# The gated MLP's first product, made for two units of 128 tokens at once in odd iterations, as three products of halved floats

## The chip, the core and the metric

The kernel runs on one core of one Trainium2 chip. The metric is the device time of one execution in microseconds; 3 runs of the kernel before gave a median of 1954.19 us (1948.88 to 1954.39). The engines are PE (matrix products), DVE, ACT and POOL (element-wise work), and SP, which only issues DMAs. Each engine takes its own instructions strictly in the order of the program and waits for semaphores that other engines count up.

## The reference

Two independent layers are computed on 4096 tokens of width 256, and then joined:

```python
# mixer: gated linear attention, 16 heads of 32, causal, decay masks for 8 heads
vp = ln(x) @ W_in; v, p = split(vp); q = softmax(ln(x) @ Wq + bq); k = softmax(ln(x) @ Wk + bk)
s = ln(silu(p) * attend(q, smear(k), v) @ W_out)
# two layers of local attention and a gated MLP, 8 heads of 64, windows of 128
for l in range(2):
    q, k, v = split(shift_token(x) @ wqkv[l])           # 256 -> 1536
    x = x + local_attention(rotary(l2norm(q)), rotary(l2norm(k)), v) @ wo[l]
    h = layernorm(shift_token(x)) * ln_g[l] + ln_b[l]
    h = h @ w1[l] + b1[l]                                # 256 -> 2 * 682
    a, g = split(h)
    x = x + (a * gelu(g)) @ w2[l] + b2[l]                # 682 -> 256
out = x_in + silu(x) * s
```

The change concerns `h @ w1 + b1`, the gate, and the second product around them.

## The kernel before, in words

The tokens are cut into 32 windows of 128. A unit is one window of one of the two layers, so there are 64 units. One iteration of the program works on several streams at once: unit `u` is projected (q, k, v, rotary), the unit before it, `a`, goes through local attention and the out projection, the one before that, `m`, goes through the MLP. The mixer runs beside them with one window in two iterations: `one` (its q, k, v products, softmaxes, key smear, scores) in odd iterations, `two` (gate, sums over the state, out product) in even ones. From the second layer on, a finishing stream `f` makes silu and the joining product. The same `body(i)` is written out by hand once for each engine (DVE from line 1318, PE from line 1720, ACT from 867, POOL from 661, SP from 540); what stands earlier in a body is issued earlier. Nothing is reordered at run time, so a wait holds back all that follows on that engine.

The MLP of one unit has 12 blocks of 128 hidden columns: 6 for values and 6 for gates (`HC` = 6; the last of each has only 42 columns that are not zero). PE turns the normalised rows `h_n` (2 transposes), ACT scales and copies them to `hT_n` (line 907), and PE makes each block with two fp32 products of 128x128 by 128 tokens (`hidden`, line 1525 through the helper `mm`): 24 products for each unit, in every iteration. In the trace one fp32 product stands as two matmul records. ACT makes the gelus (lines 944 and 846), DVE multiplies value and gate (lines 1279 and 1132), and PE adds up six fp32 products of `hid` with W2 (`mlp_out`). DVE adds the residual (line 1501).

Other products are already made from halves: a float is split into a high part, rounded to the matmul's short format (type fp32r), and the rest; `mm3` makes low by high, high by low and high by high, each one record. The query, key and value projections (512 columns of tokens or weights) and the out projection (12 products with 256 columns, line 1530 `bank<-wo_s,oT`) are made so. The low part of an activation is made by DVE there (`low_out`, `low_turned`, `low_x`).

What sets the order around the change, in an odd iteration: on PE, scores of the attention, the q projection, scores again, the mixer's q and k, the k projection, the transposes of `h_n`, transposes of the probabilities, the mixer's v, then `first_gates` (the first 4 gate blocks), the attention's product with v (`att_values`), 4 value blocks, and so on. On POOL: the mixer's subtraction of the row maxima (`sub`, line 702, waits for DVE's `qk_max`, line 1373), then four rotary products `rot_other` (line 713), then the key smear, and later a power for the norms (`root`, line 663).

Of the kernel before, what the change touches and what calls it, by code (L numbers as in the profile page):

```python
# [57 lines left out]
TAIL = HID - (HC - 1) * P  # L58

# [113 lines left out]
def build(nc, x_d, in_w, in_b, q_w, q_b, k_w, k_b, out_w, out_b, W_in, W_out, Wq, bq, Wk, bk,  # L173
# [9 lines left out]
    with ExitStack() as ctx:  # L183
# [15 lines left out]
        def tab(name):  # L199
# [20 lines left out]
        w1_s = sb("w1_s", [P, DC, 2 * HIDP])  # L220
# [28 lines left out]
        gate = sb("gate", [P, ME])  # L249
# [14 lines left out]
        go = sb("go", [P, MG * P])  # L264
# [9 lines left out]
        s_out = sb("s_out", [P, D])  # L274
# [11 lines left out]
        v_loc = sb("v_loc", [P, 2, E])  # L286
        qT = sb("qT", [P, 2, HP, P])
# [3 lines left out]
        x_res = xn  # L291
        prob = sb("prob", [P, H, 2 * P])
# [3 lines left out]
        pT = sb("pT", [P, 2, 4, P])  # L296
        oT = sb("oT", [P, 2, HP, P])
        x1 = sb("x1", [P, 2, D])
        x1_shift = sb("x1_shift", [P, 2, P])
        x1b = sb("x1b", [P, 2, D])  # L300

# [4 lines left out]
        h_n = sb("h_n", [P, D])  # L306

        rows_in, rows_mlp = h_n[0:IN_ROWS, 0:P], h_n[32:32 + ROWS - IN_ROWS, 0:P]
        hT_n = sb("hT_n", [P, DC, P])
        gel = sb("gel", [P, HC, P])  # L310
        hid = sb("hid", [P, HC, P])
        x2 = sb("x2", [P, D])
# [6 lines left out]
        y_tanh = gel[:, 0:2, :].rearrange("p a b -> p (a b)")  # L319
# [36 lines left out]
        mlp_pe = Steps(sem("mlp_pe"), "ht g0 a0 ga w2")  # L356
        mlp_act = Steps(sem("mlp_act"), "ht g0 ga")
        mlp_dve = Steps(sem("mlp_dve"), "a0 ga x2")
        rows_norm = Steps(sem("rows_norm"), "stat aggr var hn")
        mlp_pool = Steps(sem("mlp_pool"), "rstd")  # L360
# [31 lines left out]
        setup_act = Steps(sem("setup_act"), "q_0 kv_0 scale smear in_h mix_h wo_0 q_1 kv_1 wo_1")  # L392
        setup_dve = Steps(sem("setup_dve"), "rscale rneg rcopy q_0 kv_0 cols spread smear1 smear2 keep smear3 keep2 eps "
                          "in_l mix_l bias half mlp_cols wo_0 q_1 kv_1 wo_1")
# [9 lines left out]
        W1_DMAS = 2  # L404
# [4 lines left out]
        POOL_SETUP = 6  # L409
# [11 lines left out]
        def iterations(eng, body):  # L421

            edge = 4
# [9 lines left out]
            for i in range(UNITS, UNITS + 3):  # L433
                body(Unit(i // 2, i % 2, i))
# [14 lines left out]

        def following(i):  # L450

            n = i.back(-1)
            return streams(n)[0], linear(n)[0]

        def streams(i):

            return (i if i.low < UNITS else None,
                    i.back(1) if 1 <= i.low < UNITS + 1 else None,
                    i.back(2) if 2 <= i.low < UNITS + 2 else None,
                    i.back(3) if i.low >= NW + 3 else None)  # L460
# [3 lines left out]
        def _(sp):  # L464
# [12 lines left out]
            def load_w1(l):  # L477
                w1_v = w1[l].rearrange("(c p) (a n) -> p c a n", p=P, a=2)
                w1_t = w1_s[:, :, :].rearrange("p c (a n) -> p c a n", a=2)
                for a in range(2):  # L480
                    sp.dma_start(w1_t[:, :, a, 0:HID], w1_v[:, :, a, :]).then_inc(w1_loaded, 16)
# [36 lines left out]
            for l in range(LAYERS):  # L518
                for a in range(2):
# [5 lines left out]
                    sp.dma_start(rows_mlp[at + HC - 1:at + HC, 0:TAIL], v[full:HID].unsqueeze(0))\  # L525
# [14 lines left out]
            def body(i):  # L540
                proj, att_u, mlp_u, fin = streams(i)
                mix, _, y = linear(i)
                if 2 <= i.low + 1 < NW:
# [5 lines left out]
                elif i.low + 1 < UNITS and i.low + 1 >= NW:  # L549
# [3 lines left out]
                    sp.wait_ge(x2_stored, 16 * (window(n).number() + 1))  # L553
# [41 lines left out]
                if mlp_u is not None and layer(mlp_u) == 1:  # L595

                    w = window(mlp_u)
# [11 lines left out]
                if mlp_u is not None and mlp_u.low == NW - 1:  # L609
                    sp.wait_ge(mlp_pe.sem, mlp_pe.at("ga", mlp_u))  # L610
                    load_w1(1)
# [3 lines left out]
                if att_u is not None:  # L615

                    a, p = att_u, att_u.parity
                    sp.wait_ge(att_dve.sem, att_dve.at("x1", a))
                    for first, last in SHIFTS:
                        sp.dma_start(x1_shift[first + 1:last + 1, p, :], x1[first:last, p, P:D])\  # L620
                          .then_inc(shifted[p], 16)
                    if a.back(1).exists():
                        sp.wait_ge(rows_norm.sem, rows_norm.at("hn", a.back(1)))
                    if a.low + 1 < UNITS:
                        last = zero_row if a.low == NW - 1 else x1[P - 1:P, p, P:D]
                        sp.dma_start(x1_shift[0:1, 1 - p, :], last).then_inc(shifted[1 - p], 16)
# [1272 lines left out]
```

## Time and profile before

| | |
|---|---|
| median of 3 runs | 1954.19 us (1948.88 to 1954.39) |
| the profiled execution, span from first to last instruction | 1947.0 us |
| PE busy | 1897.5 us, 97% of the span, 15178 matmuls |
| DVE busy | 1734.0 us, 89% |
| ACT busy | 1220.0 us, 63% |
| POOL busy | 1060.6 us, 54% |
| granted TensorE clock, mean | 0.998 of full speed |

The span has no time of its own beside it in the results; it lies 7.2 us below the median of the runs. After the start, odd and even iterations take turns, and each kind has the same length again and again within a layer. A busy share says how long an engine had an instruction in work, not that this instruction was the one that everybody waited for; that is read from the order in time and from the waits.

### The profile page before, as it was taken

Reading aid. Unit: us, or ns where it says so; the run is one execution under the profiler, and the core shown is the slowest. Engines: PE = TensorE matmul, PEld = TensorE weight load, DVE = VectorE, ACT = ScalarE, POOL = GpSimd, SP = SyncE. Lnnn points to the kernel's source line nnn. Section 1 sums busy time; section 2 is a strip of 40 time slices with the busy share of each in tenths; the row PEclk is TensorE's granted clock in tenths of the full one; section 3 lists DMA queues with packets and bytes.
Section 4 is the critical chain, followed back from the end, with each engine's and each line's share of the span. In section 5 each row is a group of like instructions: output and inputs, shape, how many; then the busy total and the mean of one; then the engine's idle time right before and its main releaser. Section 6 shows DMA issues by size and latency. Waiting matters only on the chain.

```text
span 1947.0 us, 49031 instructions
## 1 busy us (share of the span) xinstructions
PE 1897.5 (97%) x15178; PEld 1634.0 (84%) x15178; DVE 1734.0 (89%) x5212; ACT 1220.0 (63%) x2926; POOL 1060.6 (54%) x1004
## 2 busy tenths in 40 slices
PE   5899999999999999999999999999999999999998
PEld 3788888888888888888788888888888888888887
DVE  6999899998899998899888899999899898999896
ACT  4565665666656666656666567666566666666664
POOL 3565655655556656556454565564554554564552
PEclk9999999999999999999999999999999999999999
DMA  5001000010000000000211111111111111111101
GB/s 205 24 28 31 22 27 27 24 32 25 27 24 26 28 30 23 26 30 22 66 63 44 44 34 43 35 32 30 40 35 40 38 32 30 40 35 35 41 24 34
DMA packets 81152, 72.76 MB, mean 37 GB/s; under 512 B 13484, under 2 KB 74344, under 8 KB 81096
## 3 DMA queue, kind: packets, MB, share of 16 engines
q1 hardware_dynamic: 81096, 72.05, 12.0%
q8 instruction: 31, 0.51, 0.1%
q14 instruction: 25, 0.20, 0.0%
HBM read 42.64 MB, written 16.78 MB: 31 GB/s over the span
## 4 chain that ended last, share of the span: by engine, by line
PE 63%; DVE 15%; issue 10%; ACT 5%; POOL 5%; DVEq 1%; DMA 1%; SPq 0%; POOLq 0%; ACTq 0%
PE bank L1525 37%; PE bank L1530 15%; PE bank L1537 9%; PE bank L1572 2%; POOL mix_work L727 2%; DVE prob L1048 1%; DVE rot L1447 1%; POOL k_carry L723 1%; DVE mix_work L1112 1%; DVE prob L1067 1%; ACT prob L824 1%; DVE mix_work L1111 1%; DVE hid L1279 1%; ACT prob L833 1%; ACT rot L912 1%
## 5 line engine op out<-in xcount | busy, mean ns | idle before, releaser
L1525 PE MATMUL bank<-hT_n,w_s 128*128 128x128 f32 x3072 | 399.6, 280 | 1.1 <-ACT hT_n L907 0.9
L1525 PEld LDWEIGHTS bank<-hT_n,w_s 128*128 128x128 f32 x3072 | 367.0, 191 | 28.6 <-issue 21.4
L824 ACT ACTIVATE prob<-prob,row_min 128x256 f32<-128x256 f32 x512 | 256.7, 504 | 177.6 <-DVE row_min L1048 176.1
L1530 PE MATMUL bank<-wqkv_s,xT 128*128 128x512 f32 x1152 | 316.3, 410 | 5.1 <-DVE xT L1248 1.9
L663 POOL TENSOR_TENSOR inv_norm<-sq_clip,half_neg 128x8 f32<-128x8 f32 x128 | 273.3, 2136 | 52.1 <-DVE sq_clip L1310 52.0
L1530 PEld LDWEIGHTS bank<-wqkv_s,xT 128*128 128x128 f32 x1152 | 205.9, 190 | 53.3 <-DVE wqkv_s L1225 3.7
L713 POOL TENSOR_TENSOR rot_other<-raw,rot_t 128x256 f32<-128x256 f32 x256 | 197.2, 800 | 82.4 <-ACT raw L793 82.4
L1048 DVE CUSTOM_DVE_ANT_0 prob<-bank,table,inv_norm 128x256 f32<-128x256 f32 x512 | 226.3, 479 | 3.2 <-issue 2.8
L1525 PE MATMUL bank<-w_s,hid 128*128 128x256 f32 x768 | 200.0, 384 | 0.0
L1067 DVE TENSOR_SCALAR prob<-prob,row_inv 128x256 f32<-128x256 f32 x384 | 159.0, 456 | 6.8
L793 ACT ACTIVATE pT<-bank 128x512 f32<-128x512 f32 x256 | 139.9, 607 | 30.2 <-PE bank L1537 30.1
L1537 PE MATMUL bank<-table,prob 128*128 128x128 f32 x1024 | 144.6, 274 | 1.5 <-DVE prob L1067 1.5
L1525 PEld LDWEIGHTS bank<-w_s,hid 128*128 128x128 f32 x768 | 131.2, 190 | 14.1 <-DVE hid L1279 0.2
L1572 PEld LDWEIGHTS bank<-kT,qT 64*128 64x128 f32 x1536 | 99.5, 186 | 49.4 <-issue 31.7
L1525 PE MATMUL bank<-pT,v_loc 128*64 128x128 f32 x2048 | 140.1, 279 | 0.8 <-ACT pT L793 0.7
L793 ACT ACTIVATE oT<-bank 128x256 fp32r<-128x256 f32 x128 | 50.3, 393 | 131.2 <-PE bank L1525 131.2
L1572 PE MATMUL bank<-kT,qT 64*128 64x256 f32 x1536 | 125.7, 296 | 4.0 <-DVE row_min L1048 3.6
L663 POOL TENSOR_TENSOR small_h<-small_h,half_neg 128x1 f32<-128x1 f32 x64 | 35.5, 555 | 171.9 <-DVE small_h L1292 171.9
L1537 PEld LDWEIGHTS bank<-table,prob 128*128 128x128 f32 x1024 | 119.9, 143 | 6.8 <-DVE prob L1067 2.0
L1525 PE MATMUL bank<-v_mix,mix_work 128*128 128x33 f32 x1024 | 124.8, 266 | 0.0
L1525 PEld LDWEIGHTS bank<-v_mix,mix_work 128*128 128x128 f32 x1024 | 124.5, 191 | 0.0
L1525 PEld LDWEIGHTS bank<-pT,v_loc 128*64 128x64 f32 x2048 | 109.2, 136 | 16.6 <-ACT pT L793 1.6
(180 smaller groups left out, 4314.4 us busy)
## 6 DMA issues: line engine op xcount, KB each, us to landing
k_prev<-k_carry SPq DMA_DIRECT2D x32, 224.0 KB, 2.5
x_s<-in_L_attn_x SPq DMA_DIRECT2D x32, 128.0 KB, 2.1
rot_s<-in_rotary SPq DMA_DIRECT2D x64, 64.0 KB, 2.0
rows_normalised<-xh SPq DMA_DIRECT2D x32, 128.0 KB, 1.7
y_n<-rows_normalised SPq DMA_DIRECT2D x32, 128.0 KB, 2.1
x_between_layers<-x SPq DMA_DIRECT2D x32, 128.0 KB, 1.7
s_between_passes<-s_out SPq DMA_DIRECT2D x32, 128.0 KB, 1.7
x_s<-x_between_layers SPq DMA_DIRECT2D x32, 128.0 KB, 2.1
```

The costliest lines, as they stand in the source:

```text
L663: return pool.tensor_tensor(out, in_, half_neg[:, 0:w], ALU.pow)
L713: ins = pool.tensor_tensor(o5[:, a, :, s, :], r5[:, a, :, 1 - s, :], rot_t[:, 2 + a, s, :].unsqueeze(1).to_broadcast([P, H, HD // 2]), ALU ...
L723: pool.tensor_tensor(k_carry[:, :].rearrange("p (h d) -> p h d", d=MD), k_h, k_smear[:, :].unsqueeze(2).to_broadcast([P, MH, MD]), ALU.mul ...
L727: pool.tensor_tensor(k_h, k_h, k_keep[:, :].unsqueeze(2).to_broadcast([P, MH, MD]), ALU.mult).then_inc(mix_pool.done("kkeep"), 1)
L793: return act.activation(out, in_, ACT.Copy)
L824: ins = act.activation(prob[:, h, :], prob[:, h, :], ACT.Exp, bias=row_min[:, c:c + 1], scale=-1.0, accum_out=row_sum[:, c:c + 1])
L1048: ins = dve.tensor_tensor_reduce(prob[:, h, :], b[:, j * 2 * P:(j + 1) * 2 * P], mask, inv_norm[:, a.parity, h:h + 1], 3e38, ALU.add, ALU.min,
L1067: ins = dve.tensor_scalar(prob[:, h, :], prob[:, h, :], row_inv[:, c:c + 1], None, ALU.mult)
L1525: return pe.matmul(out, lhsT, rhs, start=first, stop=last)
L1530: ins = pe.matmul(out, halved(left[:, a]), halved(right[:, b]), start=first and n == 0, stop=last and n == 2)
L1537: ins = pe.transpose(out[:, j * P:(j + 1) * P], part, ident)
L1572: ins = pe.matmul(banks[s][:, j * 2 * P:(j + 1) * 2 * P], halved(qT[rows, lo_q, h // 2, :]), halved(kT[rows, lo_k, h // 2, :, :].rearrange ...
```

## The change

Two units make a pair. All of the first product of a pair is made in one odd iteration (`hidden_pair`), one iteration after the second unit's out projection; the second product of both units is made in the even iteration that follows (`out_pair`). So an odd iteration holds 66 products of `mm3` with 256 columns of tokens (11 blocks, 2 chunks, 3 products) and no product with W2, an even one holds 12 products with W2 and no first product. The two tails of 42 columns, of values and of gates, share one block, which makes 11 blocks for 12. The stream `f` comes two iterations later, and the program has two iterations more at its end.

W1 is split into halves once in each layer, on ACT and DVE, at the end of iterations 2 and 34. The normalised rows of a pair are turned with 4 transposes; ACT writes the high part (2 instructions of 128x256) and the whole value (2 more); POOL makes the low part in `low_hidden`, between the q half and the k half of `rot_other`. PE's `gates(p, 0)` waits for it. The gates and values then go in three rounds over two banks. In PE's odd body the transposes of the rows come before `att_turn("a0")`, `gates(p, 0)` before `att_values("a")`, `values(p, 1)` before `turn_q`, `gates(p, 2)` between `out_projection` and `turn_k`, `values(p, 2)` before `mix_scores`. On ACT `gates(p, 2)` stands after the copy of `kT_mix` and ahead of the copy of `kT`; on DVE `gated(p, 2)` stands after `norm2` and ahead of `decay_scores(one, 2)`. Memory is shared anew (gate and `go` with the turned rows, gelus with a part of `mix_work`, `pT` with `qT`, `oT` with `prob`, `x2` with `x1b`, `s_out` with `y_n`).

```diff
+        gel = mix_work[:, 2 * ME:4 * ME].rearrange("p (r s t) -> p r s t", r=2, s=2)
+        with nc.sbuf_tensor("hT", [P, 2, DC, PAIR], F32) as hT:
+            pass
+        gate_go = sb("gate_go", [P, 2 * ME])
+        hT_full = gate_go[:, 2 * PAIR:4 * PAIR].rearrange("p (c t) -> p c t", c=DC)
...
-            edge = 4
+            edge = 6
...
-            for i in range(UNITS, UNITS + 3):
+            for i in range(UNITS, UNITS + 5):
...
+        def pair_of(i):
+            n = (i.low - 3) // 2 if i.c == 1 else (i.low - 4) // 2
+            return Chunk(i.k - 2 + i.c, n) if 0 <= n < PAIRS else None
...
                 if proj is not None:
                     u = proj
-                    pool.wait_ge(proj_act.sem, proj_act.at("k", u))
                     pool.wait_ge(proj_pool.sem, proj_pool.at("table", u))
...
                     for a in range(2):
+                        pool.wait_ge(proj_act.sem, proj_act.at("qk"[a], u))
+                        if a == 1 and p is not None and i.c == 1:
+                            low_hidden(p)
                         for s in range(2):
                             ins = pool.tensor_tensor(o5[:, a, :, s, :], r5[:, a, :, 1 - s, :],
...
+            def low_hidden(p):
+                pool.wait_ge(mlp_act.sem, mlp_act.at("ht", p))
+                pool.tensor_tensor(halved(hT[:, 1]), hT_full, hT[:, 0], ALU.subtract).then_inc(mlp_pool.done("hl"), 1)
...
+            def turned_hidden(p):
+                act.wait_ge(mlp_pe.sem, mlp_pe.at("ht", p))
...
+                for c in range(DC):
+                    act.activation(halved(hT[:, 0, c, :]), mlp_bank[1][:, c * PAIR:(c + 1) * PAIR], ACT.Identity,
+                                   bias=offset[:, c:c + 1], scale=gain[:, c:c + 1])
+                for c in range(DC):
+                    ins = act.activation(hT_full[:, c, :], mlp_bank[1][:, c * PAIR:(c + 1) * PAIR], ACT.Identity,
+                                         bias=offset[:, c:c + 1], scale=gain[:, c:c + 1])
+                ins.then_inc(mlp_act.done("ht"), 1)
...
+                if p is not None and i.c == 1:
+                    gates(p, 2)
...
+            def gated(p, r):
+                bias = b1_cols(pair_layer(p))
+                dve.wait_ge(mlp_pe.sem, mlp_pe.at(f"a{r}", p))
+                dve.wait_ge(mlp_act.sem, mlp_act.at(f"g{r}", p))
+                for s in range(2):
...
+                if i.low in W1_CUT:
+                    cut_w1(W1_CUT[i.low])
+                if p is not None and i.c == 1:
+                    gated(p, 2)
                 if one is not None:
+                    if p is not None:
+                        dve.wait_ge(mlp_dve.sem, mlp_dve.at("a2", p))
                     decay_scores(one, 2)
...
+            def hidden(b, at, col):
+                for c in range(DC):
+                    ins = mm3(b[:, at * PAIR:(at + 1) * PAIR], w1_s[:, :, c, col:col + P], hT[:, :, c, :],
+                              c == 0, c == DC - 1)
+                return ins
+            def gates(p, r, y):
+                if r == 0:
...
+                    pe.wait_ge(mlp_pool.sem, mlp_pool.at("hl", p))
...
+                else:
+                    pe.wait_ge(mlp_act.sem, mlp_act.at(f"g{r - 1}", p))
+                for s in range(2):
+                    j = 2 * r + s
+                    ins = hidden(mlp_bank[0], s, GATES + j * P if j < HB else LAST)
+                ins.then_inc(mlp_pe.done(f"g{r}"), 1)
...
+                if hidden_pair is not None:
+                    turn_hidden(p)
...
-                if m is not None:
-                    first_gates(m)
+                if hidden_pair is not None:
+                    gates(p, 0, y)
+                if out_pair is not None:
+                    mlp_out(p, 0, 0, 2)
...
+                if hidden_pair is not None:
+                    values(p, 1)
...
+                if hidden_pair is not None:
+                    gates(p, 2, y)
+                if out_pair is not None:
+                    mlp_out(p, 1, 0, 2)
...
+                if hidden_pair is not None:
+                    values(p, 2)
```

## Rows read from the trace of the kernel before

**Rows 1.** Stretches of one odd and one even iteration, first and second layer.
```profile
core 0: us, PE busy (x) PEld busy (x) DVE busy (x) ACT busy (x) POOL busy (x), PEclk, DMA share, GB/s
811.08:839.05 27.97, 27.92 (x234) 23.65 (x233) 25.53 (x77) 18.62 (x48) 18.27 (x19) 1.00 0.09 28
839.05:870.50 31.45, 30.96 (x245) 27.24 (x244) 28.37 (x91) 18.80 (x44) 15.65 (x15) 1.00 0.08 25
1406.64:1434.94 28.30, 28.25 (x234) 23.73 (x233) 26.05 (x73) 19.08 (x47) 18.47 (x17) 1.00 0.13 41
1434.94:1465.63 30.69, 30.65 (x243) 27.22 (x242) 27.54 (x85) 18.97 (x46) 14.08 (x12) 1.00 0.11 31
```

**Rows 2.** Timeline, PE, odd iteration: start us, us, line, operands, count, [idle before].
```profile
811.08 0.98 PE L1572 MATMUL bank<-kT,qT 64*128 64x256 f32 x12
...
821.26 1.95 PE L1525 MATMUL bank<-hT_n,w_s 128*128 128x128 f32 x16
823.14 1.09 PE L1525 MATMUL bank<-pT,v_loc 128*64 128x128 f32 x16
...
832.62 1.68 PE L1530 MATMUL bank<-wo_s,oT 128*128 128x256 f32 x12
834.13 1.03 PE L1525 MATMUL bank<-w_s,hid 128*128 128x256 f32 x4
```

**Rows 3.** Timeline, PE, end of the even iteration.
```profile
863.68 1.68 PE L1530 MATMUL bank<-wo_s,oT 128*128 128x256 f32 x12
...
865.83 1.03 PE L1525 MATMUL bank<-w_s,hid 128*128 128x256 f32 x4
866.70 0.60 PE L1537 MATMUL bank<-table,go 128*128 128x128 f32 x4
```

**Rows 4.** Groups by line, whole run: operands, count | busy us, mean ns.
```profile
L713 POOL TENSOR_TENSOR rot_other<-raw,rot_t 128x256 f32<-128x256 f32 x256 | 197.2, 800 | 82.4 <-ACT raw L793 82.4
L1530 PE MATMUL bank<-wo_s,oT 128*128 128x256 f32 x768 | 107.2, 290 | 0.9 <-DVE oT L1236 0.9
...
L745 POOL TENSOR_TENSOR gate<-k_carry,gate 128x512 f32<-128x512 f32 x32 | 66.5, 2079 | 2.5
...
L846 ACT ACTIVATE gel<-bank,cols 128x128 f32<-128x128 f32 x128 | 40.1, 365 | 18.3 <-PE bank L1525 18.3
...
L738 POOL TENSOR_TENSOR k_dec<-mix_work,table 128x512 f32<-128x512 f32 x32 | 33.5, 1048 | 4.3 <-DVE mix_work L1435 4.3
```

**Rows 5.** Timeline, POOL, the same odd iteration.
```profile
821.05 1.96 POOL L702 TENSOR_TENSOR mix_work<-mix_work,qk_max 128x1024 f32<-128x1024 f32 x1 [1.41 <-DVE qk_max L1373]
822.96 2.84 POOL L713 TENSOR_TENSOR rot_other<-raw,rot_t 128x256 f32<-128x256 f32 x4
```

**Rows 6.** Timeline, DVE, the same odd iteration into the even one.
```profile
819.75 1.22 DVE L1373 TENSOR_REDUCE qk_max<-mix_work 128x32 f32<-128x1024 f32 x1
...
836.69 0.68 DVE L1243 TENSOR_TENSOR kT<-bank,kT 128x512 fp32r<-128x512 f32 x1
...
837.61 0.41 DVE L1111 TENSOR_TENSOR mix_work<-bank,table 128x256 f32<-128x256 f32 x1
...
840.81 0.47 DVE L1048 CUSTOM_DVE_ANT_0 prob<-bank,table,inv_norm 128x256 f32<-128x256 f32 x1
```

**Rows 7.** Timeline, DVE, the even iteration.
```profile
856.11 0.42 DVE L1236 TENSOR_TENSOR oT<-bank,oT 128x256 fp32r<-128x256 f32 x1 [1.56 <-ACT oT L793]
...
860.02 1.11 DVE L1279 SCALAR_TENSOR_TENSOR hid<-bank,cols,gel 128x128 f32<-128x128 f32 x4
...
863.12 0.41 DVE L1236 TENSOR_TENSOR oT<-bank,oT 128x256 fp32r<-128x256 f32 x1
```

**Rows 8.** Groups by line: the split of the projection's weights on DVE.
```profile
L1225 DVE TENSOR_TENSOR wqkv_s<-wqkv_s_in,wqkv_s 128x2048 fp32r<-128x2048 f32 x2 | 4.6, 2293 | 1.8 <-ACT wqkv_s L793 1.8
```

**Rows 9.** Timeline, DVE, the last residual sum of the run.
```profile
1942.52 0.43 DVE L1501 TENSOR_TENSOR x<-bank,x1b 128x256 f32<-128x256 f32 x1 [1.32 <-PE bank L1525]
```

**Rows 10.** A stretch near the start, with the granted clock as PEclk.
```profile
34.10:40.90 6.80, 4.76 (x21) 3.46 (x20) 4.42 (x16) 2.07 (x7) 0.00 (x0) 0.50 0.00 1
```

**Rows 11.** Timeline, PE, just ahead of that stretch.
```profile
33.71 0.44 PE L1537 MATMUL bank<-table,xn 128*128 128x128 f32 x2 [2.91 <-DVE xn L1019]
```

More of the change, by code:

```diff
@@ L291, in build @@
         x_res = xn
+        with nc.sbuf_tensor("oT", [P, 2, HP, P], F32) as oT:
+            pass
         prob = sb("prob", [P, H, 2 * P])
@@ L594, in body @@
                     sp.dma_start(out_f[rows, :], x_in[:, :]).then_inc(out_stored, 16)
-                if mlp_u is not None and layer(mlp_u) == 1:
-                    w = window(mlp_u)
+                if loads is not None:
+                    w = window(loads)
                     rows = row(w)
@@ L624, in body @@
                     if a.low + 1 < UNITS:
-                        last = zero_row if a.low == NW - 1 else x1[P - 1:P, p, P:D]
-                        sp.dma_start(x1_shift[0:1, 1 - p, :], last).then_inc(shifted[1 - p], 16)
-                if mlp_u is not None and layer(mlp_u) == 0:
-                    rows = row(mlp_u)
-                    sp.wait_ge(mlp_dve.sem, mlp_dve.at("x2", mlp_u))
-                    sp.dma_start(x2_d[rows, :], x2[:, :]).then_inc(x2_stored, 16)
+                        last = zero_row if a.low == NW - 1 else x1[P - 1:P, q, P:D]
+                        sp.dma_start(x1_shift[0:1, 1 - q, :], last).then_inc(shifted[1 - q], 16)
+                if p is not None and i.c == 0 and pair_layer(p) == 0:
+                    for c in range(2):
+                        sp.wait_ge(mlp_dve.sem, mlp_dve.at("x", p))
+                        sp.dma_start(x2_d[row(member(p, c)), :], x2[:, c, :]).then_inc(x2_stored, 16)
                 if att_u is not None and att_u.low == NW - 1:
@@ L963, in body @@
                     copy(v_loc[:, proj.parity, :], proj_bank[:, :]).then_inc(proj_act.done("v"), 1)
-                if m is not None:
-                    last_gates(m)
+                if p is not None and i.c == 1:
+                    gates(p, 1)
                 if one is not None:
@@ L1428, in body @@
                     cut_wo(WO_CUT[i.low])
-                if m is not None and one is None:
-                    gated(m)
                 if one is not None:
@@ L1454, in body @@
                     gate_read(two)
-                if m is not None and one is None and i.low != UNITS:
-                    hidden_tail(m)
                 if u is not None:
@@ L1460, in body @@
                     norm1(nxt)
-                if m is not None and one is not None:
-                    hidden_tail(m)
+                if p is not None and i.c == 1:
+                    gated(p, 1)
                 if two is not None and i.low < UNITS:
@@ L1807, in body @@
                     att_values("b", a, att_bank[1])
-                if m is not None and i.low != UNITS:
-                    hidden(m, mlp_bank[0], 2, 4, 2).then_inc(mlp_pe.done("ga"), 1)
                 if two is not None and i.low < UNITS:
@@ L1813, in body @@
                     state_sum(two, 1)
-                if m is not None and one is None and i.low != UNITS:
-                    mlp_out(m, 0, 2)
                 if one is not None:
```

340 lines of the change are left out of this document (183 added, 157 removed).

## The prediction

> **What bounds the kernel now.** I read the stretches of single iterations first, then the order in time of each engine inside one odd and one even iteration, then the groups by line for prices, and the granted clock last. In the stretches the reader is to see PE busy for 27.92 of 27.97 us in an odd iteration and 30.96 of 31.45 in an even one, and nearly the same in the second layer [rows 1]: PE sets both lengths. But DVE is not far behind, 28.37 of 31.45 us in the even one [rows 1], and POOL, with 18.27 us of work in the odd one, is idle in the wrong places: it has nothing to do until DVE's row maxima are there, and then a long queue. So the questions are how much PE work goes, from which kind of iteration, and whose answer PE must wait for next.
>
> **The change part by part. PE's own work.** One fp32 product of the first kind costs 0.235 us: 16 records (8 products) from 821.26 to 823.14 [rows 2]; 24 of them are 5.64 us in each iteration. A product with W2 costs 0.435 us: two from 865.83 to 866.70 [rows 3]; six are 2.6 us. A product of halves with 256 columns stands in the out projection: 12 from 832.62 to 834.13 [rows 2], 0.126 us each. The busy time of the whole group gives 107.2/768 = 0.140 [rows 4], and one 128-column record of the first product 1.88/16 = 0.118 [rows 2]; these are my ends, and I take 0.126, since the shape is the same. 66 products are then 8.3 us (7.8 to 9.2). Two more transposes are about 0.2 us. An odd iteration so changes by -5.64 - 2.6 + 8.3 + 0.2 = +0.3 us, an even one, which loses its first product and its two transposes and doubles its W2 products, by -5.64 - 0.2 + 2.6 = -3.2 us. All that PE saves lies in the even iteration.
>
> **The new wait in the odd iteration.** PE reaches the first gates 821.26 - 811.08 = 10.2 us after the iteration's start [rows 2], 10.4 with the two transposes. There it now waits for the low part from POOL. POOL's order is: subtract the row maxima, two rotary products, then the low part. The subtraction starts at 821.05, right behind DVE's maxima (819.75 + 1.22) [rows 5, 6], that is 10.0 us after the start, and takes 1.96 us [rows 5]: 11.9. DVE's queue up to those maxima is untouched, so this can't come sooner. Two rotary products at 0.71 (2.84/4 [rows 5]) to 0.80 us [rows 4] bring 13.4. The low part is one POOL instruction over 128x512 with both inputs in SBUF; two such are in the trace, 1.05 us for `k_dec` and 2.08 us for the gate's sum [rows 4]. I take 1.2, nearest to the first, since DVE mostly reads a bank or waits in that stretch; the ends give 14.45 to 15.5, mine 14.6 us. The wait is 14.6 - 10.4 = 4.2 us (4.05 to 5.1), and as PE works without a pause here now, nothing hides it. Queued behind the waiting product on PE are the attention's product with v, the value blocks and the v projection; for the first of these ACT's copy and DVE's low part of it wait, and behind that DVE's rotary, key sum and gating.
>
> The Trainium skill, "SBUF — State Buffer", section "Who interferes with whom", says that DVE with two SBUF inputs, or in a mode that uses two ports, and GpSimd block each other for a whole instruction. The trace agrees as far as the same shape takes 1.05 and 2.08 us [rows 4]. If DVE's weighing of the probabilities caught the low part, it would cost 2.08: by that 0.9 us more in each odd iteration, +27 us in all.
>
> **The tail of the odd iteration.** The next iteration's first scores go into a bank that `decay_scores(one, 2)` must have read. That starts at 837.61 and, with its second half, ends near 838.3 [rows 6], 0.75 us ahead of PE at 839.05 [rows 1]. Now two gelus (0.37 us each [rows 4], wider here) stand ahead of ACT's copy of kT, for which DVE's 836.69 waits [rows 6]; DVE has the third gating (two instructions of 256 columns, an estimate of 0.8 us from 0.41 for a 256-column read of a bank [rows 6]) between kT and the decay; and PE, with four W2 products fewer (1.7 us) and six short ones more (0.76) behind the transposes of k, comes 0.9 us sooner. Of 0.75 - 0.7 - 0.8 - 0.9 = -1.65 some lies beside PE's own third round; I take a wait of 0.7 us, with 0 and 1.65 as ends. The odd iteration thus grows by 0.3 + 4.2 + 0.7 = 5.2 us, to about 33.2.
>
> **The even iteration.** Here DVE takes over. It starts its scores at 840.81, 1.76 us after PE's start, and hands the last low half to the out projection at 863.12 + 0.41 [rows 6, 7]: 22.7 us. From this go the gating (1.04 us between 860.02 and its successor) and the wait of 1.56 us for ACT [rows 7], which falls away because no gelus stand ahead of ACT's copy: 20.1. With a start 2.0 us after PE's (the decay at the end came later) the out projection starts at 22.3; from there to the end stand 870.50 - 863.68 = 6.8 us [rows 1, 3], plus 0.87 for two more W2 products there: 29.95 us, 1.5 less than 31.45. PE alone would allow -3.2; these are the ends, and I take -1.5. I use the same for the second layer, whose rows are alike [rows 1].
>
> **At no cost.** The four wide ACT copies in place of two narrow ones delay ACT's square and copies by about 1 us, but PE is in its new wait then; without that cover they would cost up to 1 us. The sum with b2 now stands in the middle of POOL's body, and the residual waits for it; it is done some 6 us before. Stores of two windows together, the second store that the second layer's loads wait for, and the shared memory only ask for what earlier order already gives; each could cost a DMA's landing at most, in one iteration.
>
> **Once.** Splitting W1 covers 2816 columns; 2048 took DVE 2.29 us [rows 8], so 3.15 us (1.2 less for the part that ACT's half hides, up to 2.6 more for ACT's own), 4.5 taken, twice; iteration 2 has lost its MLP, 3 us. So +6. At the end, the last pair's chain (copies, POOL, 8.3 us of first product, 5.2 of second) is some 9 us longer than that of one unit, and two windows instead of one must go through the single buffers of the finish; one takes 4.5 us from its sum at 1942.52 to the end [rows 9], two about 9; 1.5 us comes off the iteration before. So +12.
>
> **The clock.** Its level was full in all four iterations [rows 1]. Near the start PE had waited 2.91 us, did two transposes [rows 11], and then ran at half, 1.2 GHz, for 6.8 us in which it was busy 4.76 [rows 10]; such a fall costs up to 2.4 us. A wait of 4.2 us in each odd iteration is longer, but with PE at full work right before and after. I take 0.3 us for each, +9, and keep 0 and 2.4 as ends.
>
> The Trainium skill, "TensorE: Matmul & The Clock Gate", section "HAM oscillation — how this bites in real kernels", warns that waits of PE between bursts throttle it again each time. The one fall in this trace agrees; the rule speaks against this change.
>
> **The sum.** 31 odd iterations with a pair x 5.2 = +161; 30 even ones x -1.5 = -45; +6, +12, +9: +143 us. The profiled span of 1947.0 becomes 2090. The runs' median, 1954.19, stands 7.2 us above that span; I keep that and predict 2097 us.
>
> **The rivals.** First, the wait alone: no tail, no fall of the clock, and PE keeps all 3.2 us in the even iteration. 31 x (0.3 + 4.05) - 30 x 3.2 + 18 = +57, 2011 us (1995 with the cheaper product). For it speaks that DVE has pauses left; against it that DVE's queue in the even iteration has hardly any before the out projection but the one already counted [rows 7]. Second, the clock falls in each odd iteration, and 1.5 us of the 2.4 is lost there: 2097 - 9 + 46 = 2134 us. The length of the wait speaks for it, the dense work around it against it. Third, on the other side, faster: the low part is there when PE asks. Then 31 x 0.3 - 96 + 18 = -69, 1885 us, or 1936 if DVE holds the even iteration at -1.5. It decides at 10.4 us after the start: POOL would need the low part before the subtraction, but it starts that only at 10.0 us and holds the low part behind it [rows 5]. Last, that the products of halves are no cheaper than their busy share, 0.140: +0.9 in each odd iteration, 2125 us, inside the forecast's range.
>
> **How the numbers follow.** Forecast 0.53, wait alone 0.2, falling clock 0.2, faster 0.05, and 0.02 for a case in which the terms cancel. The range goes from 1990, the cheap end of the first rival, to 2165, the falling clock with the longer POOL instruction. 0.3%, some 6 us, is what a measurement of this kernel can tell from no change: faster 0.05, same 0.02, slower 0.93.
>
> **What would show it.** A wait of 4 to 5 us of PE ahead of the first product with `hT` in every odd iteration, released by POOL; odd iterations of 33 us, even ones of 30; PE's first scores of the even iteration released by DVE's decay; products of halves 0.126 us apart; PE's busy share near 87%. I am wrong if that wait is under 2 us, if the even iteration falls to 28 us, or if the granted clock falls below 0.95 on average.

## The result, and the profile after

The changed kernel takes 2147.1 us (median of 4 runs, 2144.1 to 2149.6) where the kernel before takes 1952.0 in the same comparison: 1.101 times as long, interval 1.099 to 1.103. The profiled execution has a span of 2147.8 us, 200.8 more than before; TensorE's busy share is 88%, its mean granted clock 0.947. I cut both traces at the first scores of each iteration and added up the differences; `after - before`, in us:

```
to the first scores                        +3.9
iterations 1 and 2                         +0.7
odd iterations with a pair (3 to 63, 31)   +224.0   predicted +161 and, for the clock, +9
even iterations (4 to 62, 30)               -44.1   predicted  -45
from the last scores to the end            +16.4   predicted  +12
sum                                       +200.9   predicted +143, with +6 for W1's splits
```

The predicted +6 has no line of its own here: it falls in iterations 2, 3 and 35.

The first view is again that of stretches, for [rows 1]: an odd and an even iteration of the first layer, then of the second (columns: length, busy time of PE, PE's weight loads, DVE, ACT and POOL, granted clock, DMA).

```profile
882.32:917.48 35.16, 29.38 (x241) 25.65 (x241) 25.14 (x76) 20.96 (x49) 19.26 (x20) 0.95 0.11 32
917.48:947.16 29.68, 28.44 (x205) 23.58 (x206) 27.25 (x85) 13.82 (x34) 14.58 (x14) 1.00 0.05 15
1925.08:1960.66 35.58, 30.26 (x241) 26.34 (x240) 25.27 (x71) 20.81 (x49) 18.64 (x18) 0.90 0.13 38
1960.66:1989.86 29.20, 28.03 (x206) 23.56 (x206) 26.75 (x80) 14.47 (x36) 13.34 (x12) 1.00 0.08 25
```

The odd iteration is 7.2 us longer than in [rows 1], the even one 1.5 to 1.8 us shorter, and the clock is no longer full in the odd ones. The order in time of PE in that first odd iteration, for [rows 2], shows where:

```profile
882.32 0.98 PE L1644 MATMUL bank<-kT,qT 64*128 64x256 f32 x12
...
892.28 0.60 PE L1609 MATMUL bank<-table,prob 128*128 128x128 f32 x4
896.88 2.93 PE L1602 MATMUL bank<-hT,w_s 128*128 128x256 f32 x12 [4.01 <-POOL hT L820]
899.74 1.23 PE L1597 MATMUL bank<-pT,v_loc 128*64 128x128 f32 x16
900.90 1.68 PE L1602 MATMUL bank<-hT,w_s 128*128 128x256 f32 x12
902.42 1.03 PE L1609 MATMUL bank<-table,prob 128*128 128x128 f32 x8
...
915.90 0.43 PE L1609 MATMUL bank<-table,xn 128*128 128x128 f32 x2 [0.62 <-DVE xn L1085]
917.48 0.96 PE L1644 MATMUL bank<-kT,qT 64*128 64x256 f32 x12 [1.15 <-DVE mix_work L1178]
```

PE waits 4.01 us ahead of the first gates, which start 14.56 us after the iteration's start. The first 12 products of halves then take 2.86 us to the next row, the second 12 only 1.52 (0.127 each): the first run at half clock. At the end there are two more waits, 0.62 us ahead of the transposes of x and 1.15 ahead of the next scores. POOL's order, for [rows 5], names the first one's cause, the subtraction and two rotary products ahead of the low part:

```profile
892.29 1.95 POOL L734 TENSOR_TENSOR mix_work<-mix_work,qk_max 128x1024 f32<-128x1024 f32 x1 [1.42 <-DVE qk_max L1451]
894.21 1.40 POOL L747 TENSOR_TENSOR rot_other<-raw,rot_t 128x256 f32<-128x256 f32 x2
895.57 1.26 POOL L820 TENSOR_TENSOR hT<-gate_go,hT 128x512 fp32r<-128x512 f32 x1
```

The granted clock before stood at half only near the start [rows 10] and in the last 1.5 us, behind PE's last product. Now it falls in every odd iteration with a pair and at the start of some even ones. Two stretches: the first gates of that iteration, and the gates with the attention's values behind them in the second layer's odd one (the column ahead of the last two is the clock).

```profile
896.88:899.74 2.86, 2.85 (x12) 2.63 (x12) 2.73 (x7) 1.93 (x2) 1.38 (x2) 0.50 0.00 0
1939.54:1944.30 4.76, 4.76 (x28) 4.21 (x28) 3.56 (x11) 3.04 (x4) 2.93 (x4) 0.50 0.00 0
```

DVE at the end of the odd iteration, for [rows 6]: it waits for ACT's copy of kT, which stands behind two gelus, and does the third gating ahead of the decay.

```profile
914.75 0.69 DVE L1330 TENSOR_TENSOR kT<-bank,kT 128x512 fp32r<-128x512 f32 x1 [1.65 <-ACT kT L840]
915.36 0.40 DVE L1085 TENSOR_SCALAR xn<-x_s,mv_x,small_x 128x256 f32<-128x256 f32 x1
915.68 0.86 DVE L1203 SCALAR_TENSOR_TENSOR hid<-bank,cols,mix_work 128x256 f32<-128x256 f32 x2
...
917.01 0.41 DVE L1178 TENSOR_TENSOR mix_work<-bank,table 128x256 f32<-128x256 f32 x1
```

And in the even iteration, for [rows 7]: the wait of 1.56 us for ACT is gone. Behind kT's wait the next one that DVE's order shows is for POOL, at 941.94, 24 us into the even iteration.

```profile
933.14 0.42 DVE L1323 TENSOR_TENSOR oT<-bank,oT 128x256 fp32r<-128x256 f32 x1
...
941.94 0.93 DVE L1169 TENSOR_TENSOR state<-bank,state 32x66 f32<-32x66 f32 x4 [1.11 <-POOL state L800]
```

The view of waits of PE over the whole run (us in all, times, longest); none of these waits comes to more than 3.5 us in the trace of before:

```profile
PE bank L1602 <- POOL hT L820: 118.8, 30, 4.4
PE bank L1644 <- DVE mix_work L1178: 37.5, 32, 1.8
...
PE bank L1609 <- DVE xn L1085: 13.4, 17, 2.9
```

At the end of the run PE makes the last pair's two products in one piece, 66 records of halves and then 12 fp32 products with W2 (24 records), each behind a wait that no other work fills. In the kernel before, the last unit's 24 fp32 products took 5.5 us there and its six with W2 2.8.

```profile
2122.61 9.35 PE L1602 MATMUL bank<-hT,w_s 128*128 128x256 f32 x66 [4.42 <-POOL hT L820]
2133.27 5.45 PE L1597 MATMUL bank<-w_s,hid 128*128 128x256 f32 x24 [1.31 <-DVE hid L1203]
```

### The profile page after: what moved, and what is told of

Read it like the earlier page. It is cut to its first block, busy times and chain, and to the rows that moved or that the text cites. A ratio compares the mean times of both kernels' runs of the same rounds, so it can differ in the third digit from the quotient of the medians.

```text
span 2147.8 us, 46113 instructions
## 1 busy us (share of the span) xinstructions
PE 1896.9 (88%) x14218; PEld 1611.8 (75%) x14218; DVE 1706.0 (79%) x4991; ACT 1141.8 (53%) x2675; POOL 1058.9 (49%) x1037
## 4 chain that ended last, share of the span: by engine, by line
PE 35%; issue 30%; POOL 18%; DVE 12%; ACT 3%; POOLq 1%; DMA 1%; SPq 0%; DVEq 0%; ACTq 0%
PE bank L1602 19%; PE bank L1597 12%; PE bank L1609 4%; POOL rot_other L747 4%; POOL gate_go L794 2%; POOL inv_norm L694 2%; POOL hT L820 2%; POOL x1b L780 1%; POOL k_carry L792 1%; DVE prob L1133 1%; POOL rot_t L727 1%; POOL small_h L694 1%; DVE oT L1323 1%; DVE mix_work L1178 1%; DVE mix_work L1177 1%
## 5 line engine op out<-in xcount | busy, mean ns | idle before, releaser
L1602 PE MATMUL bank<-hT,w_s 128*128 128x256 f32 x2112 | 328.9, 310 | 125.8 <-POOL hT L820 118.8
L1602 PEld LDWEIGHTS bank<-hT,w_s 128*128 128x128 f32 x2112 | 298.2, 212 | 144.0 <-POOL hT L820 125.9
L1602 PE MATMUL bank<-wqkv_s,xT 128*128 128x512 f32 x1152 | 333.6, 427 | 12.2 <-DVE xT L1335 8.5
L694 POOL TENSOR_TENSOR inv_norm<-sq_clip,half_neg 128x8 f32<-128x8 f32 x128 | 252.8, 1975 | 89.4 <-DVE sq_clip L1387 83.8
L1602 PEld LDWEIGHTS bank<-wqkv_s,xT 128*128 128x128 f32 x1152 | 216.3, 199 | 65.9 <-DVE xT L1335 13.7
L1644 PE MATMUL bank<-kT,qT 64*128 64x256 f32 x1536 | 132.4, 307 | 38.8 <-DVE mix_work L1178 37.5
L1597 PE MATMUL bank<-pT,v_loc 128*64 128x128 f32 x2048 | 159.4, 304 | 0.7 <-ACT pT L840 0.7
L1597 PEld LDWEIGHTS bank<-pT,v_loc 128*64 128x64 f32 x2048 | 125.9, 153 | 33.7 <-issue 27.2
L1323 DVE TENSOR_TENSOR oT<-bank,oT 128x256 fp32r<-128x256 f32 x128 | 53.8, 420 | 114.0 <-ACT oT L840 113.8
L918 ACT ACTIVATE mix_work<-bank,cols 128x256 f32<-128x256 f32 x192 | 84.1, 475 | 99.3 <-PE bank L1602 98.8
```

The source lines that it names most:

```text
L694: return pool.tensor_tensor(out, in_, half_neg[:, 0:w], ALU.pow)
L918: ins = act.activation(gel[out, r % 2, s, :], mlp_bank[0][part, s * PAIR:(s + 1) * PAIR], ACT.Gelu, bias=bias[part, HC + j:HC + j + 1])
L1323: dve.tensor_tensor(halved(oT[:, 1, first:first + 2, :]), att_bank[1][:, 0:2 * P].rearrange("p (b i) -> p b i", b=2), oT[:, 0, first:first ...
L1597: return pe.matmul(out, lhsT, rhs, start=first, stop=last)
L1602: ins = pe.matmul(out, halved(left[:, a]), halved(right[:, b]), start=first and n == 0, stop=last and n == 2)
L1644: ins = pe.matmul(banks[s][:, j * 2 * P:(j + 1) * 2 * P], halved(qT[rows, lo_q, h // 2, :]), halved(kT[rows, lo_k, h // 2, :, :].rearrange ...
```

## The experiments

Ratios are to the kernel before on the same chip (its median 1954.6 to 1955.4 there, 1953.6 for the last one). Theory A: the low part is late because of POOL's order, and the wait, the clock that falls behind it and the tail make the loss. The rivals are in the expectations.

**e1: the low part first on POOL.**

```diff
+                if p is not None and i.c == 1:
+                    low_hidden(p)
                 if one is not None:
                     n = one
                     pool.wait_ge(mix_dve.sem, mix_dve.at("max", n))
...
-                        if a == 1 and p is not None and i.c == 1:
-                            low_hidden(p)
```

> Edit: on POOL the low part of the turned hidden rows is made ahead of the subtraction qk - max, not behind it and half of the rotation; nothing else differs from the changed kernel (2147.1 us). Theory A (the low part comes too late because of POOL's order, and the TensorE wait of 4.0 us that this makes, 30 times 3.96 = 118.8 us, carries most of the loss; the fall of the clock behind it carries some 1.4 us more each time): the low part comes about 2.6 us earlier, the wait falls to about 1.4 us in each odd iteration, -78 us, and if the clock then stays at full another -40: 2030 to 2070 us. Rival B (what ends the odd iteration is the subtraction's own followers, exp and the key chain on DVE, so what the low part gains the subtraction loses): within 15 us of 2147, or slower, with the wait moved to the products behind the gates.

2094.4 us, 1.072 (1.070 to 1.073): 53 us less, outside A's range and outside B's. The wait fell to 1.43 us in the iteration that I read, as expected (47.9 us in 30 waits, 118.8 before), and the first layer's odd iterations ran at full clock (32.85 us). But a good part of the gain came back at once: the second value products now waited for the first gating on DVE. So A has its mechanism, and its price was too high. PE's waits in this kernel:

```profile
PE bank L1600 <- DVE hid L1201: 52.8, 31, 3.4
PE bank L1600 <- POOL hT L818: 47.9, 30, 4.4
PE bank L1642 <- DVE mix_work L1176: 37.8, 32, 1.8
```

What B names is not what brought it back. The exponentials behind the subtraction, the key sum and the first gating, in e1 (iteration from 853.12) and then in the changed kernel (from 882.32):

```profile
867.27 1.07 ACT L1002 ACTIVATE mix_work<-mix_work 128x1024 f32<-128x1024 f32 x1
869.13 0.68 DVE L1476 TENSOR_REDUCE qk_sum<-mix_work 128x16 f32<-128x512 f32 x1
875.20 0.86 DVE L1201 SCALAR_TENSOR_TENSOR hid<-bank,cols,mix_work 128x256 f32<-128x256 f32 x2
...
896.46 1.07 ACT L1004 ACTIVATE mix_work<-mix_work 128x1024 f32<-128x1024 f32 x1
898.34 0.67 DVE L1478 TENSOR_REDUCE qk_sum<-mix_work 128x16 f32<-128x512 f32 x1
904.79 0.87 DVE L1203 SCALAR_TENSOR_TENSOR hid<-bank,cols,mix_work 128x256 f32<-128x256 f32 x2
```

The subtraction starts 1.9 us later in e1, but the exponentials start 14.1 us and the key sum 16.0 us after the iteration's start in both, since ACT comes to the exponentials only then. The gating starts at 22.1 us in e1 and at 22.5 in the changed kernel: it was as late before, and PE's long wait had hidden it.

**e2: work that nobody needs, inside the wait.**

```diff
-                    pe.wait_ge(mlp_pool.sem, mlp_pool.at("hl", p))
                     if y is not None:
                         pe.wait_ge(mix_act.sem, mix_act.at("gt", y))
+                    for n in range(8):
+                        transposes(mlp_bank[0], [ident] * 4)
+                    pe.wait_ge(mlp_pool.sem, mlp_pool.at("hl", p))
```

> Edit: ahead of the wait for the low part TensorE makes 32 more transposes of the identity into a bank that the gates overwrite; the low part comes when it came. It adds about 3.3 us of work inside a wait of 4.0 us and takes nothing away. Theory A, its part on the clock (the 4.0 us wait itself makes the granted clock fall, and the 12 gate products at half clock, 2.93 us in place of 1.52, are on the path): the fall goes, about -1.4 us in each of 30 odd iterations, 2105 us (2090 to 2125), in spite of more work. Rival C (the fall costs nothing that counts, since TensorE waits again further on, or it has another cause): within 6 us of 2147, or up to 20 us slower where the transposes end behind the low part.

2098.5 us, 1.072 (1.069 to 1.074): 49 us less for 32 transposes more. PE in one odd iteration of the first layer, the gates 1.60 us ahead of the next row instead of 2.86:

```profile
875.84 3.66 PE L1609 MATMUL bank<-table 128*128 128x128 f32 x32
880.04 1.68 PE L1602 MATMUL bank<-hT,w_s 128*128 128x256 f32 x12 [0.54 <-POOL hT L820]
881.64 1.09 PE L1597 MATMUL bank<-pT,v_loc 128*64 128x128 f32 x16
```

Odd iterations became 1.3 us shorter in the first layer and 2.0 in the second, where the fall had reached the attention's values too. The gates start 14.59 us after the iteration's start (at 865.45), as in the changed kernel, so that is the clock's price by itself: C is out.

**e3: the pairs, but fp32 products.**

```diff
-                    ins = mm3(b[:, at * PAIR:(at + 1) * PAIR], w1_s[:, :, c, col:col + P], hT[:, :, c, :],
-                              c == 0, c == DC - 1)
+                    ins = mm(b[:, at * PAIR:(at + 1) * PAIR], w1_in[:, 1, c, col:col + P], hT_full[:, c, :],
+                             c == 0, c == DC - 1)
```

(and without the low part, the split of W1 and ACT's rounded copies)

> Edit: the pairs over 256 tokens, their order and their buffers stay, but the first product is fp32 again (22 products of 256 columns by odd iteration in place of 66 of halves); no low part, no split of W1, two activations of ACT in place of four. Theory A (the late low part is what costs): fp32 products cost about 0.43 us each, 9.5 us by pair against 66 x 0.127 = 8.4, so +1.1 us; the wait of 4.0 us and the clock fall of 1.4 us go; -4.3 us in 30 odd iterations, 2018 us (1995 to 2050). Rival D (taking two units at once, with its longer odd iteration and its tail, is what costs, whatever the products are): 2110 us or more. Rival E (the products' price is what matters): slower than 2147, by 1.1 us x 31 = 34 us, 2180.

2058.6 us, 1.053 (1.051 to 1.054): faster than the changed kernel by 89 us, so E is out; the time lies between A's range and D's. Odd iterations of the first layer still take 32.2 us, 4.2 more than in [rows 1]; PE's busy time is 1.8 us of that, and the rest is waiting, for the first gating and for the decay. A stretch, and two waits of PE over the run:

```profile
843.59:875.81 32.22, 29.69 (x219) 24.32 (x219) 25.77 (x76) 19.81 (x47) 19.08 (x19) 1.00 0.12 37
...
PE bank L1586 <- DVE hid L1194: 40.4, 32, 2.6
PE bank L1633 <- DVE mix_work L1169: 37.7, 32, 1.6
```

That this rest comes from the order of the pair's pieces on DVE and ACT is not shown here; e9 and e12 try it.

**e5: the tail moved.**

```diff
-                if p is not None and i.c == 1:
-                    gated(p, 2)
                 if one is not None:
-
-                    if p is not None:
-                        dve.wait_ge(mlp_dve.sem, mlp_dve.at("a2", p))
                     decay_scores(one, 2)
...
+                if p is not None and i.c == 1:
+                    gated(p, 2)
```

(ACT copies kT ahead of the third gelu, which gets its own buffer)

> Edit: the third gate of a pair gets a buffer of its own in the dead half of qk; ACT copies kT ahead of the third GELU, and DVE multiplies the third gate behind the score products of decay instead of ahead of them. The late low part stays. Theory A, its part on the tail (the third gate's GELU and product stand in front of what the next scores and the next transposes of x wait for: TensorE waits 0.62 + 1.15 us at the end of an odd iteration): the waits fall to about 0.3 us, -1.4 us in 31 odd iterations, 2103 us (2090 to 2125). Rival B (what ends the odd iteration is DVE's amount of work, whatever its order): within 10 us of 2147.

2147.6 us, 1.098 (1.096 to 1.100): nothing. The same two iterations as above:

```profile
881.16:915.18 34.02, 29.53 (x241) 25.65 (x240) 24.59 (x74) 20.24 (x48) 19.29 (x20) 0.95 0.10 29
915.18:945.66 30.48, 28.52 (x206) 23.59 (x206) 28.03 (x87) 14.46 (x35) 14.61 (x14) 1.00 0.06 19
```

The odd one became 1.1 us shorter (0.8 on the first layer's mean) and the even one 0.8 longer, DVE's 0.86 us of gating; over the run the odd ones lost 21 us and the even ones gained 22. From kT at 914.75 on, DVE's order in the changed kernel shows no wait for 26 us, and a piece moved inside that stretch changes nothing. Here B is right and A's reading of the two waits as a cost of their own is wrong: they show where PE meets DVE.

**e8 and e9: three orders more.** e8 has e1's order, the products of v ahead of the first gates on PE, and the first gating early on DVE; e9 also has ACT's copy of kT ahead of the third gelu.

```diff
+                if u is not None and hidden_pair is not None:
+                    pe.wait_ge(proj_act.sem, proj_act.at("k", u))
+                    proj_linear(u, "v", 2 * E)
                 if hidden_pair is not None:
                     gates(p, 0, y)
...
                 if a is not None:
                     low_out(a, 0, "pva", "la")
+                if p is not None and i.c == 1:
+                    gated(p, 0)
```

> Edit: the low part first on POOL, as in e1_low_first (2094.4 us), and two moves more: on TensorE the products of v stand ahead of the first gates, to fill what was left of the wait for the low part (1.43 us), and on DVE the first gate's multiply stands ahead of the rotation's cosine product, not behind the key chain, to take away the wait of 1.38 us of the second values for it (52.8 us in all). Theory A' (waits of TensorE in an odd iteration add up, each goes once its cause is gone): -2.8 us in each of 30 odd iterations, 2010 us (1995 to 2035). Rival B' (DVE sets the pace from kT's copy through the even iteration, as the moved tail showed, and in odd iterations as well, once its idle time is used): less than half of it, 2055 us or more.

> Edit: e8_gated_early, and ACT copies kT ahead of the third GELU; the third gate's multiply stays where it was. Here, other than in e5_tail, no work of DVE is moved into the even iteration: DVE's wait of 1.66 us for kT shrinks by the GELUs' 0.96. Theory A': -0.9 us in 31 odd iterations against e8, 1980 to 1995 us. Rival B' (DVE's tail is full): within 6 us of e8. Neither is under the time before, since the even iteration is still bound by DVE and the ends cost some 20 us more than before.

2008.7 us, 1.028 (1.026 to 1.030), and 1993.9 us, 1.022 (1.020 to 1.025). Both as A' said. In e9 the odd iteration of the first layer is at 30.0 us, at full clock:

```profile
813.64:843.67 30.03, 28.61 (x241) 24.27 (x240) 25.87 (x76) 20.75 (x49) 19.81 (x20) 1.00 0.11 33
843.67:873.37 29.70, 28.46 (x205) 23.58 (x205) 27.26 (x85) 13.85 (x34) 14.61 (x14) 1.00 0.06 19
```

So 153 of the 195 us were order, and what hangs on it, the clock included, and not work. The pair of iterations now takes 59.7 us against 59.4 in [rows 1]. What e9's span still has over that of before, 41.1 us, lies in iteration 3 (3.9), iteration 35 with the second split of W1 (7.8), the end (16.8) and, for most of the rest, the second layer.

**e12: e9 with fp32 products**, the edit of e3 on e9.

> Edit: e9_all (1993.9 us) with the first product in fp32 again, so no low part on POOL, no split of W1, two activations of ACT in place of four. Theory A' (TensorE's own work counts in odd iterations): products +1.1 us in each of 31 odd iterations, W1's split gone (-7), 2021 us (2010 to 2035). Rival B' (DVE sets the pace in both iterations, and whether the products are halves or fp32 doesn't show): 1980 to 1992 us.

1994.6 us, 1.022 (1.020 to 1.024), as e9; this lies between the two ranges, nearer to B'. Odd iterations are 0.4 us longer in the first layer and 0.1 shorter in the second, and W1's split is gone. Once the order is right, the halves neither gain nor cost in the whole time. Against e3, with the same products in the first order, it is 64 us less: that much of e3's rest was order.

**e7: one part alone, the shared block of W1's tails, in the kernel before.**

```diff
-                hidden(m, mlp_bank[0], 0, HC, 4).then_inc(mlp_pe.done("g0"), 1)
+                hidden(m, mlp_bank[0], 0, HB, 4).then_inc(mlp_pe.done("g0"), 1)
...
-                    hidden(m, mlp_bank[0], 2, 4, 2).then_inc(mlp_pe.done("ga"), 1)
+                    hidden(m, mlp_bank[0], 2, 4, 1).then_inc(mlp_pe.done("ga"), 1)
```

> Edit: the kernel before, with one part of the change alone: the two tails of W1 share one block of 128 columns, so the first product of a unit takes 22 fp32 products in place of 24; no pairs, no halves. Row of before: 3072 records of these products, 399.6 us busy in 64 units, so 0.26 us for each product and 0.52 us of TensorE's work less in each of 64 iterations. If TensorE's own work sets these iterations, as its share says (27.9 of 28.0 us in odd ones, 31.0 of 31.5 in even ones): up to -33 us, 1922 us. If the work of another engine takes over in even iterations (DVE works 28.4 of their 31.5 us and waits for the rest): -0.52 us in odd ones alone, -17 us, 1938. If the part costs as much as it saves (GELU and the gate's product on parts of the partitions): within 6 us of 1955.

1946.9 us, 0.996 (0.995 to 0.998): faster by 8 us, less than either gain expected and a little more than the range for none. In PE's order of an odd iteration, before (first fence) and in e7, the products at 830.33 and 834.30 have halved, and 2.3 us later nothing is left: the out projection starts 21.54 and 21.53 us after its iteration (at 811.08 and 815.02).

```profile
830.33 1.16 PE L1525 MATMUL bank<-hT_n,w_s 128*128 128x128 f32 x8
831.33 0.60 PE L1537 MATMUL bank<-table,mix_work 128*128 128x128 f32 x4
831.76 0.60 PE L1537 MATMUL bank<-table,rot 128*128 128x128 f32 x4
```

```profile
834.30 0.71 PE L1533 MATMUL bank<-hT_n,w_s 128*128 128x128 f32 x4
834.85 0.60 PE L1545 MATMUL bank<-table,mix_work 128*128 128x128 f32 x4
835.46 0.66 PE L1545 MATMUL bank<-table,rot 128*128 128x128 f32 x4
```

PE waits for DVE's `rot` instead (7.0 us in 16 waits, 1.8 in one before). Only the second layer's even iterations became shorter, by the full 0.44 us. A busy share of 27.92 in 27.97 us hid that DVE's chain was just as long there.

**e10, e11, e13: DVE's chain shortened too.** The cosine product goes ahead of the low half of oT: in e10 in e7's kernel, in e11 in the kernel before, both times in all iterations; in e13 in e7's kernel and in even iterations alone, as printed.

```diff
-                if a is not None:
+                if a is not None and one is not None:
                     low_out(a, 0, "pva", "la")
...
+                if a is not None and one is None:
+                    low_out(a, 0, "pva", "la")
```

> Edit: e7_tails_only (W1's tails share a block, nothing else of the change; 1946.9 us beside 1954.6) and one move on DVE: the rotation's cosine product goes ahead of the low half of oT, which DVE waits for (0.71 us in an odd iteration, 1.55 in an even one, 61.5 us in all). Theory G (in e7 TensorE's 0.45 us came back at the transposes of rot and at oT because DVE's chain is just as long; the move takes 0.7 to 1.5 us out of that chain): the 0.45 us stay in most iterations, -20 to -29 us against e7, 1918 to 1927. Rival H (another chain is as long, ACT's or the next scores'): within 6 us of e7.

> Edit: the kernel before with that move on DVE alone. Theory G (two chains of nearly one length, TensorE's and DVE's; shortening one alone gives nothing): within 6 us of 1954.6, as TensorE's work is what it was. Rival H' (DVE's chain is what sets the iteration, TensorE's busy share only looks full): -20 us or more, 1935 or less.

> Edit: e7_tails_only with the cosine product ahead of the low half of oT in even iterations alone. In e10_tails_cos the even iterations of the first layer took 30.8 us in place of 31.4, and the odd ones 28.4 in place of 28.0, since there DVE then waited 1.77 us for the transfer of k's carried rows. If the two are independent, 15 even iterations give 0.6 us each and the odd ones stay: 9 us less than e7, 1938 us; if the odd iteration takes back what the even one gave (the loss sits in the iteration pair, not in the order), within 3 us of e7's 1946.9 or e10's 1944.5.

e10: 1944.5 us, 0.995 (0.994 to 0.997), about as e7 and so in H's range. e11: 1957.8 us, 1.002 (1.001 to 1.004), as G said: DVE's chain made shorter by itself gives nothing. In the first layer's odd iterations the move uncovers a third chain in e10, a transfer of k's carried rows that POOL's products gate:

```profile
835.80 0.69 DVE L1443 TENSOR_TENSOR mix_work<-mix_work,k_prev 128x512 f32<-128x512 f32 x1 [1.77 <-DMA k_prev<-k_carry]
```

In the first layer that is H for odd iterations (28.4 us in place of 28.0) and G for even ones (30.8 in place of 31.4); in the second layer e10's iterations are as long as e7's. e13: 1941.2 us, 0.994 (0.993 to 0.996), the lowest ratio here, though its interval overlaps those of e7 and e10. The time lies between the two that were expected. Its even iteration of the first layer takes 31.0 us, not the 30.8 expected, and the odd one 28.0 as in e7.

## Why the prediction was right, and which terms were off

**The total** was forecast at 2097 us and came out at 2147, well inside the range, but not by the likeliest case (0.53): what happened is the rival with the falling clock (0.2). Of the signs, the wait, the even iterations, the decay that releases the first scores, the products' price and the busy share came as said; odd iterations took 35.2 us and not 33; and one of the three signs of being wrong came too, a mean granted clock of 0.947 to 0.952 in the four executions, under 0.95 in three. The range was right, with the right wait in it; the clock it covers only by way of that rival.

**The wait** was right in place, cause and size: 4.2 us predicted, 3.96 on the mean of 30; gates 14.6 us after the start, measured 14.56; the low part 1.2 us, measured 1.27 on the mean, so DVE's weighing of the probabilities did not double it. e1 took its cause away and the wait fell to 1.43.

**PE's work** was right: products of halves 0.126, measured 0.127 us apart. In the odd iteration PE's busy time without what the half clock added is about as before, in the even one 2.5 us less (3.2 predicted).

**The even iteration** was right: 29.95 predicted, 29.7 and 29.2 measured, bound by DVE, as e5 shows by its 22 us.

**The clock** is the term that was mis-sized most: 0.3 us for each odd iteration, where e2 gives 1.3 in the first layer and 2.0 in the second, some 50 us in all. With the fall gone, in e2, the odd iterations with a pair are 173 us longer than before, against the 161 predicted without the clock. The span grew by 201 us where 143 were forecast; some 42 of the 58 between them are this term. The likeliest case took the dense work around the wait for a protection; the rival that put 1.5 us on it (2134 us) was nearer. The Trainium skill, "TensorE: Matmul & The Clock Gate", section "HAM oscillation — how this bites in real kernels", puts the loss at half of the throttled time; as an estimate by that, 2.86 and 4.76 us of half clock would cost 1.4 and 2.4, and e2's 1.3 and 2.0 lie a little below.

**The tail** was predicted at 0.7 us with an end at 1.65; PE waits 1.15 us there for the decay and 0.62 for x in the first layer. But e5 showed that it isn't a sum of PE's waits: DVE's own work runs through it. What helped was to end DVE's idle time earlier, as e8 and e9 did.

**At no cost** stood ACT's four wide copies, under the cover of PE's wait. They cost nothing there, but DVE's key sum starts 16.0 us after the iteration's start and not 14.8 as before; in e3, with two of the copies and without the low part, it is at 14.8 again. In e1, with less cover, this is in what came back.

**Once**: the end was 16.4 us and not 12, with the pair's two products and their two waits in one chain. Iterations 3 and 35, behind W1's splits, are 1.4 and 4.5 us longer than the mean of their layer's other odd ones, together near the 6 predicted. The start's +3.9 us isn't the change's: e9, with all of it in another order, starts 0.1 us later than the kernel before, and e7, without pairs, 4.0.

**What the prediction took for granted** and e7 refuted is that PE alone sets the iterations of the kernel before; it does so only in the second layer's even ones. The faster rival, with the low part there in time, would not have come to 1885 or 1936 us: in e9, where most of the wait is gone, the odd iteration of the first layer is still 2.1 us longer than before (0.3 predicted) and the whole takes 1993.9.

**Open**: why some executions come to their first scores 3 to 4 us later; what the second layer still loses in e9; why e13's even iterations are 0.2 us longer than e10's. A low part made on DVE wasn't tried.

## What to carry to other kernels

Before giving an engine with a long queue a new step on the path, find the place in its queue and add up what stands ahead of it; a wait that this makes costs up to its length and, in these traces, the slower clock that comes with it on TensorE; what it hides on the other engines shows when it goes. A busy share near 100% does not prove that the engine sets the pace: take a little of its work away and see whether the iteration follows. Where two chains are equally long, move idle time, not work: what was moved inside a stretch without a pause came back a stage later here.

## What the runs showed of the hardware

A wait of PE of mostly 3.8 to 4.1 us came with a stretch at 1.2 GHz in each odd iteration with a pair, though PE had worked without a pause before it; the 3.66 us of transposes of e2 with a wait of 0.54 us kept 2.4 GHz. In e1 a wait of 1.43 us did not bring the fall in the first layer's odd iterations; in the second layer's, two waits of 1.59 and 1.86 us in one iteration were followed by a stretch at half clock in some (mean granted clock 0.95 over 1874.12 to 1908.89).
